# Latent attention in a one-core fused kernel: scores made once and their exponentials transposed, values multiplied 256 wide, the division moved into the pairs

## The chip, the cores and the metric

The kernel runs as one program on one core of a Trainium2 chip. The metric is the device time of one execution in microseconds (us); the figure for a kernel is the median of several runs. The engines of the core work side by side, each on its own instruction stream, and meet through semaphores: TensorE (PE, with its weight loads PEld), VectorE (DVE), ScalarE (ACT), GpSimd (POOL) and SyncE (SP, which issues DMAs here).

## The reference

The whole program is a stack of eight residual blocks over 1024 tokens of 256 channels. The change lies in the first, a causal latent attention of 16 heads. Cut to what matters:

```python
q  = rmsnorm(x @ Wq_a, q_norm_w) @ Wq_b          # 16 heads: 128 plain + 64 rotated channels
kv = rmsnorm(x @ Wkv_a, kv_norm_w) @ Wkv_b       # latent of 64 channels, then 16 heads of keys and values
qf, kf = concat(q_pass, rope(q_rot)), concat(k_pass, rope(k_rot))
scores = where(causal, einsum('bqhd,bkhd->bhqk', qf, kf) * scale, -inf)
p = softmax(scores)                              # over the keys
o = einsum('bhqk,bkhd->bqhd', p, v).reshape(B, T, 16 * 128) @ Wo
x = x + o
```

The kernel folds the key half of `Wkv_b` into the queries and its value half into `Wo`. So keys and values of all heads are the one latent of 64 channels (with 64 rotated channels beside it for the scores), and every head works with 128-channel queries against the same keys.

## The kernel before

All arrays live in SBUF in tiles of 128 tokens; eight tiles make the sequence. The first attention has three stages: `latent_projections` (L136 on), `latent_heads` (L725 to L882) and `latent_output` (L885 to L981). After them come experts, a plain attention, experts again, a 16-head attention, and three more blocks, which the change leaves alone.

`latent_heads` goes over eight pairs of heads (`double_pairs`, L714: two pairs written out, a loop over four, two written out). The order on each engine is fixed by the order of the code, and each engine waits in that order. In a pair there are four units (head, block of four query tiles). For every unit the scores are made twice. First `scores` (L520 on) makes them with the queries on the partitions, in one float32r product (L763) and a causal addition (L529); DVE takes the row maxima (L613) and puts their negatives on diagonals (L625, `diag`). Then `transposed` (L533 on) makes them with the keys on the partitions, at full precision, as three float32r products of high and low halves (`split3`, L66 to L68), a product that adds the negative maximum by `ones` times `diag` (L544), and the causal addition (L546). ACT takes the exponential out of PSUM into `p` (L591). `values` (L550 on) multiplies each 128x128 block of `p`, as the stationary operand in plain float32, by the 64 latent channels and a column of ones (L556), so the row sums come as a 65th column; DVE copies the result (L633) to `g.u`. The fractions `AHEAD` and `BEHIND` (L466) place the next unit's scores and the unit before's values between the transposed scores.

The queries of the next pair are made from weights that SP loads (L752, L753), by four matmuls in plain float32 a half (L778, L779), split by ACT and DVE (L815, L840); POOL splits the rotated rows (L871, L876). SP also loads the expert weights `w1` (L756) during the heads, into `g.space`.

`latent_output` takes one token tile at a time: DVE's reciprocal of the row sums (L964) and their product (L968), eight transposes (L935), copies by ACT (L954) and DVE (L977), eight products with `g.wvo` (L943), the addition to `X` (L973). ACT and DVE split `w1` into halves beside it (L956, L980), POOL splits `w2` (L921, L923).

Of the kernel before, what the change touches and what calls it, by code (L numbers as in the profile page):

```python
# [723 lines left out]

def latent_heads(nc, g, dram):  # L725

    with ExitStack() as ctx:
# [7 lines left out]
        waiter = b.sb("waiter", [1, 1])  # L737
# [6 lines left out]
        rope_lo = b.sem("rope_lo")  # L744
        block = ctx.enter_context(nc.Block())

        @block.sync
        def _(sp):
            def load(p, first):
                if not first:  # L750
                    sp.wait_ge(qabs_done, 2 * p)
                sp.dma_start(wq0[:], g.wq[:, ds(p, 1), 0:P].squeeze(1)).then_inc(wq_loaded, 16)  # L752
                sp.dma_start(wq1[:], g.wq[0:QR1, ds(p, 1), P:2 * P].squeeze(1)).then_inc(wq_loaded, 16)  # L753
# [3 lines left out]
            with sp.Fori(2, NP) as p:  # L757
                load(p, False)

        @block.tensor  # L760
        def _(pe):
            def product(pe, out, s, head, q, k0, k1, stop):
                return pe.matmul(out, q_h[:, s, head, q * P:(q + 1) * P], g.kt_h[:, head, k0 * P:k1 * P],  # L763
                                 start=True, stop=stop)

            def product_t(pe, out, s, head, k, q0, q1):
                keys, cols = slice(k * P, (k + 1) * P), slice(q0 * P, q1 * P)
                split3(pe, out, (g.kt_h[:, head, keys], g.kt_l[:, head, keys]),
                       (q_h[:, s, head, cols], q_l[:, s, head, cols]), True, False)
# [11 lines left out]
            def queries_ready(p, halves=2):  # L781
                pe.wait_ge(q_hi, 4 * p + 2 * halves)
                pe.wait_ge(q_lo, 4 * p + 2 * halves)
                pe.wait_ge(rope_hi, 2 * p + 2)
                pe.wait_ge(rope_lo, 2 * p + 2)

            def pair(n, s, first, last):
                for u in range(att.NU):
                    if u == att.NU - 1 and not last:
                        queries_ready(n + 1)  # L790
                    extra = (lambda: queries(n + 1, u // 2, False)) if u % 2 == 0 and not last else None
                    att.tensor_step(pe, n, s, u, product, product_t, lambda s, head, k: g.vext[:, k, :],
                                    not first, not last, first, extra)
# [3 lines left out]
            pe.wait_ge(att.ones_done, 1)  # L797
            queries_ready(0, 1)
            for i in range(len(att.S_JOBS[0])):
                att.scores(pe, 0, 0, 0, i, product, True)  # L800
            queries(0, 1, True)
            queries_ready(0)
            double_pairs(pe, pair)
            for j in range(4):
                att.values(pe, NP - 1, 1, att.NU - 1, j, lambda s, head, k: g.vext[:, k, :], False)

        @block.scalar
        def _(act):
            def high(p, s, half, first):
                if half == 0 and not first:  # L810

                    act.wait_ge(att.trans_done, att.NTR * (p - 1))
                cols = slice(half * 512, (half + 1) * 512)
                act.wait_ge(qabs_done, 2 * p + half + 1)
                act.activation(q_h[KL:P, s, 0, cols], ps_q[KL:P, :], ACT.Copy,  # L815
                               scale=g.kvw_s[KL:P, 0:1]).then_inc(q_hi, 1)
                act.activation(q_h[0:KL, s, 1, cols], ps_q[0:KL, :], ACT.Copy,
                               scale=g.kvw_s[0:KL, 0:1]).then_inc(q_hi, 1)

            def pair(n, s, first, last):  # L820
                for u in range(att.NU):
                    jobs = len(att.T_JOBS[u])
                    for i in range(jobs):
                        if i == jobs - 2 and u % 2 == 0 and not last:
                            high(n + 1, 1 - s, u // 2, first)
                        att.exponential(act, n, u, i, first)

            for head, rows in ((0, slice(0, DR)), (1, slice(DR, P))):
                act.activation(q_h[rows, 0, head, :], g.qrt[rows, 0, :], ACT.Copy).then_inc(rope_hi, 1)
            act.wait_ge(g.kvw_scaled, 1)  # L830
            for half in range(2):
                high(0, 0, half, True)
            double_pairs(act, pair)

        @block.vector
        def _(v):
            def low(p, s, half):
                cols = slice(half * 512, (half + 1) * 512)
                v.wait_ge(q_hi, 4 * p + 2 * half + 2)
                v.scalar_tensor_tensor(q_l[KL:P, s, 0, cols], ps_q[KL:P, :], g.kvw_s[KL:P, 0:1],  # L840
                                       q_h[KL:P, s, 0, cols].bitcast(F32), ALU.mult, ALU.subtract).then_inc(q_lo, 1)
                v.scalar_tensor_tensor(q_l[0:KL, s, 1, cols], ps_q[0:KL, :], g.kvw_s[0:KL, 0:1],  # L842
                                       q_h[0:KL, s, 1, cols].bitcast(F32), ALU.mult, ALU.subtract).then_inc(q_lo, 1)

            def out(n, head, q0):
                return g.u[:, q0:q0 + 4, ds(2 * n + head, 1), :].squeeze(2)

            def pair(n, s, first, last):
                for u in range(att.NU):
                    att.vector_step(v, n, u, out, not first, not last, first)  # L850
                    if u % 2 == 0 and not last:
                        low(n + 1, 1 - s, u // 2)
            att.make_ones(v)
            v.wait_ge(rope_hi, 2)
            for head, rows in ((0, slice(0, DR)), (1, slice(DR, P))):
                v.tensor_tensor(q_l[rows, 0, head, :], g.qrt[rows, 0, :], q_h[rows, 0, head, :].bitcast(F32),
                                ALU.subtract).then_inc(rope_lo, 1)
            low(0, 0, 0)
            att.maxima(v, 0, 0, True)
            low(0, 0, 1)  # L860
            double_pairs(v, pair)
            att.vector_end(v, NP - 1, out)

        @block.gpsimd
        def _(pool):
            def rope_rows(p, s, first):
                if not first:
                    pool.wait_ge(att.trans_done, att.NTR * (p - 1))
                    pool.tensor_tensor(waiter[:], g.neg_half[0:1, 0:1], g.neg_half[0:1, 0:1], ALU.add)
                for head, rows in ((0, slice(0, DR)), (1, slice(DR, P))):  # L870
                    pool.tensor_copy(q_h[rows, s, head, :], g.qrt[rows, ds(p, 1), :].squeeze(1)).then_inc(rope_hi, 1)  # L871

# [1634 lines left out]
```

## Time and profile before

| what | value |
|---|---|
| median of 3 runs | 1523.37 us (1520.31 to 1526.06) |
| profiled execution | 1520.59 us, of which span 1518.8 us |
| PE, PEld busy | 1359.4 us (90%), 1074.6 us (71%) |
| DVE, ACT, POOL busy | 711.6 (47%), 526.8 (35%), 213.0 us (14%) |
| mean granted clock of TensorE | 0.936 of full |
| pairs of `latent_heads`, 110.5 to 481.7 us | 371.2 us: PE 368.5, DVE 160.2, ACT 113.5, POOL 42.4 |
| `latent_output`, 482.2 to 538.0 us | 55.8 us: PE 43.6, DVE 31.6, ACT 10.8, POOL 12.3 |

The profile is one execution. Matmuls overlap in the pipeline, so the time that one takes from the stream is read from the start of one to the start of the next, not from its duration. A granted clock of 1.00 is the upper of two levels, 2.4 GHz; 0.50 is 1.2 GHz.

### The profile page before, as it was taken

To read this page: it belongs to the slowest core of one execution; us is meant where nothing else is said; L and a number is where in the kernel's file an instruction comes from. 1 tells how busy PE (TensorE), PEld (TensorE's weight loads), DVE (VectorE), ACT (ScalarE), POOL (GpSimd) and SP (SyncE) were. 2 spreads that over 40 slices of the span, in tenths; PEclk is the share of its full clock that TensorE was granted. 3 is DMA by queue.
4 is the path that set the end of the run, shared out by engine and by line. 5 is a ranking of instruction groups with operands and counts; after the bars stand their busy time and mean duration, and the time that the engine had idled before them with its cause. 6 is when DMAs were issued, how large, how long until landed. Compare 5 with 4: busy or idle time off the path is not lost. (4 is left out here: it accounts for less than half of the span.)

```text
span 1518.8 us, 22440 instructions
## 1 busy us (share of the span) xinstructions
PE 1359.4 (90%) x7668; PEld 1074.6 (71%) x7668; DVE 711.6 (47%) x1727; ACT 526.8 (35%) x1093; POOL 213.0 (14%) x233
## 2 busy tenths in 40 slices
PE   6959999999999789988989987699999995986598
PEld 3527887787787689976889986466666663863487
DVE  4744444444442655642346555544444436325431
ACT  3523333332331245532235544243444343222022
POOL 3530111101100200011000000000000006332032
PEclk9969999999998999986999998799999996996799
DMA  4211000000001000000000010211111100000000
GB/s 151 63 47 48 4 1 4 4 3 3 1 1 44 0 29 0 0 1 0 0 21 1 0 50 36 63 32 33 32 32 32 32 7 1 0 25 0 0 1 28
DMA packets 27347, 31.41 MB, mean 21 GB/s; under 512 B 18656, under 2 KB 22096, under 8 KB 26512
## 3 DMA queue, kind: packets, MB, share of 16 engines
q1 hardware_dynamic: 26048, 29.53, 6.6%
q10 hardware_dynamic: 1232, 0.98, 0.2%
q8 instruction: 42, 0.69, 0.2%
q14 instruction: 25, 0.20, 0.0%
HBM read 19.17 MB, written 1.05 MB: 13 GB/s over the span
## 5 line engine op out<-in xcount | busy, mean ns | idle before, releaser
L591 ACT ACTIVATE a_p<-a_ps_t 128x512 f32<-128x512 f32 x192 | 94.4, 492 | 228.4 <-PE a_ps_t L546 159.0
L675 PE MATMUL c_ps_u<-g_space,c_v_s 128*128 128x512 f32 (+3 forms) x384 | 147.8, 495 | 0.0
L556 PE MATMUL a_ps_u<-h_vext,a_p 128*128 128x65 f32 x1152 | 147.3, 273 | 0.0
L556 PEld LDWEIGHTS a_ps_u<-h_vext,a_p 128*128 128x128 f32 x1152 | 141.9, 193 | 2.1
L591 ACT ACTIVATE g_space<-c_ps_t 128x512 f32<-128x512 f32 x192 | 92.3, 490 | 146.6 <-PE c_ps_t L546 120.3
L613 DVE TENSOR_REDUCE c_part<-c_ps_s 128x1 f32<-128x512 f32 (+3 forms) x128 | 74.3, 590 | 80.9 <-PE c_ps_s L529 42.9
L613 DVE TENSOR_REDUCE a_part<-a_ps_s 128x1 f32<-128x512 f32 (+3 forms) x128 | 73.8, 590 | 74.8 <-PE a_ps_s L763 46.9
L1719 PE MATMUL c_ps_s<-f_w_l,f_w_h 128*128 128x512 f32 (+1 forms) x192 | 97.2, 509 | 10.1 <-DMA c_v_s<-ch_vh 9.2
L66 PE MATMUL m_ps_b<-m_w_h,m_xt_h 128*128 128x352 f32 (+1 forms) x288 | 99.4, 345 | 2.0 <-DVE m_xt_l L1161 2.0
L68 PE MATMUL m_ps_b<-m_w_h,m_xt_l 128*128 128x352 f32 (+1 forms) x288 | 95.0, 330 | 0.0
L67 PE MATMUL m_ps_b<-m_w_l,m_xt_h 128*128 128x352 f32 (+1 forms) x288 | 94.6, 328 | 0.0
L675 PEld LDWEIGHTS c_ps_u<-g_space,c_v_s 128*128 128x128 f32 x384 | 67.4, 192 | 28.2 <-issue 20.1
L1723 PE MATMUL c_ps_t<-f_w_h,f_w_l 128*128 128x512 f32 x192 | 85.7, 446 | 0.3 <-DVE c_diag L625 0.3
L763 PE MATMUL a_ps_s<-h_kt_h,a_q_h 128*128 128x512 f32 (+1 forms) x192 | 77.6, 418 | 8.4 <-DVE a_q_l L842 3.4
L66 PE MATMUL a_ps_t<-a_q_h,h_kt_h 128*128 128x512 f32 x192 | 76.8, 400 | 0.7 <-DVE a_diag L625 0.7
L1139 ACT ACTIVATE m_silu<-m_ps_b 128x176 f32<-128x176 f32 x144 | 44.0, 317 | 90.8 <-PE m_ps_b L68 89.6
L1173 DVE SCALAR_TENSOR_TENSOR m_hid<-m_ps_b,m_comb,m_silu 128x176 f32<-128x176 f32 x128 | 49.7, 400 | 47.8 <-ACT m_silu L1139 45.6
L544 PE MATMUL c_ps_t<-c_diag,c_ones 128*128 128x512 f32 x192 | 67.1, 350 | 0.0
L544 PE MATMUL a_ps_t<-a_diag,a_ones 128*128 128x512 f32 x192 | 66.8, 348 | 0.0
L67 PE MATMUL a_ps_t<-a_q_l,h_kt_h 128*128 128x512 f32 x192 | 66.7, 347 | 0.0
L68 PE MATMUL a_ps_t<-a_q_h,h_kt_l 128*128 128x512 f32 x192 | 66.4, 346 | 0.0
L66 PE MATMUL m_ps_y<-m_w_h,m_hid_h 128*128 128x256 f32 (+1 forms) x208 | 62.6, 301 | 0.0
(360 smaller groups left out, 3175.0 us busy)
## 6 DMA issues: line engine op xcount, KB each, us to landing
a_wh<-wh SPq DMA_DIRECT2D x8, 576.0 KB, 3.7
f_w_h<-ch_qks SPq DMA_DIRECT2D x16, 256.0 KB, 4.1
f_w_l<-ch_qks SPq DMA_DIRECT2D x8, 512.0 KB, 5.0
g_space<-w SPq DMA_DIRECT2D x1, 3176.0 KB, 10.8
c_w_raw<-w SPq DMA_DIRECT2D x1, 2048.0 KB, 9.6
mr_w_raw<-w SPq DMA_DIRECT2D x1, 1536.0 KB, 7.0
c_v_s<-ch_vh SPq DMA_DIRECT2D x8, 136.0 KB, 5.5
g_X<-x SPq DMA_DIRECT2D x1, 1024.0 KB, 5.0
```

The source lines that it names most:

```text
L66: pe.matmul(out, lh, rh, start=start, stop=False)
L67: pe.matmul(out, lh, rl, start=False, stop=False)
L68: return pe.matmul(out, ll, rh, start=False, stop=stop)
L544: mm = pe.matmul(out, self.ones[:], self.diag[:, u % 2, q0 - 4 * blk:4, :], start=False, stop=not masked)
L556: mm = pe.matmul(self.ps_u[:, u % 2, j * self.width:(j + 1) * self.width], self.p[:, self.p_row[u] + k, j * P:(j + 1) * P], value(s, head, ...
L591: act.activation(self.p[:, self.p_row[u] + k, cols], self.ps_t[:, job % self.SLOTS_T, cols], ACT.Exp).then_inc(self.exp_done, 1)
L613: v.tensor_reduce(out, self.ps_s[:, job % self.SLOTS_S, 0:(k1 - k0) * P], AX, ALU.max, negate=True).then_inc(self.max_done, 1)
L675: mm = pe.matmul(self.ps_u[:, u % 2, q0 * P:4 * P], value(s, head, k), self.p[:, self.p_row[u] + k, q0 * P:4 * P], start=(k == 0), stop=(k ...
L763: return pe.matmul(out, q_h[:, s, head, q * P:(q + 1) * P], g.kt_h[:, head, k0 * P:k1 * P], start=True, stop=stop)
L1173: v.scalar_tensor_tensor(out, up, comb[:, k - 1:k], silu[:, k % 2, :], ALU.mult, ALU.mult).then_inc(hid_done, 1)
L1719: return pe.matmul(out, q_s[:, s, head, q * P:(q + 1) * P], k_s[:, s, k0 * P:k1 * P], start=True, stop=stop)
L1723: pe.matmul(out, k_s[:, s, k * P:(k + 1) * P], q_s[:, s, head, q0 * P:q1 * P], start=True, stop=False)
```

## The change

Scores are now made once, per query tile of 128 (16 tiles in a pair, `LatentTiles`): the three float32r products, with the queries as the stationary operand, over up to 1024 keys, and the causal addition. DVE takes one maximum over the whole row, ACT takes the exponential into `p` with the negative maximum as its bias and sums the row with it (`accum_out`, into `wsum`). TensorE then transposes each 128x128 block of `p`, up to four blocks into one of two PSUM slots; ACT copies the slot out as float32r (`pt_h`), DVE subtracts (`pt_l`). Two neighbouring query tiles together are the moving operand, 256 wide, of the values: stationary is `v3`, the latent's high and low halves side by side (high, low, high, so that each head finds its sum in its own half of the partitions). ACT copies one half of the partitions (`u_corr`), DVE adds the other (`g.ut`, already transposed for the output).

After the last exponential of a pair DVE takes the reciprocals of the 16 row sums. SP stores them into DRAM and loads them back spread over 64 partitions for each head; POOL multiplies a pair's `g.ut` by them during the next pair. `latent_output` then has neither reciprocals nor transposes: eight products a tile, two PSUM buffers. Because `p` now lies in `g.space`, `w1` is loaded in `latent_output`, in eight pieces.

```diff
-        att = CausalHeads(b, g, KL + 1)
+        p = g.space[:, 0:lt.SLOTS_P * T].rearrange("p (s c) -> p s c", s=lt.SLOTS_P)
+        ps_s = b.ps("ps_s", [P, 2, 2, 512])
+        ps_t = b.ps("ps_t", [P, lt.SLOTS_T, 512])
+        ps_u = b.ps("ps_u", [P, 512])
...
+            def spread(n, s, first):
+                sp.wait_ge(rsum_done, n + 1)
+                sp.dma_start(rows_out[ds(n, 1)].squeeze(0).rearrange("h (q p) -> p (h q)", p=P), rsum[:, s],
+                             allow_slow_non_contiguous=True).then_inc(rows_stored, 16)
+                sp.wait_ge(rows_stored, 16 * n + 16)
+                if not first:
+                    sp.wait_ge(divided_done, n)
+                for head, rows in enumerate(HALVES):
+                    sp.dma_start(den[rows, :], rows_out[ds(n, 1), head, :].broadcast_to([KL, T])).then_inc(den_loaded, 16)
+            def pair(n, s, first, last):
+                if not last:
+                    load(n + 1, False)
+                spread(n, s, first)
             load(0, True)
-            load(1, False)
-            sp.dma_start(g.w1_raw, dram["w1"]).then_inc(g.loaded_w1, 16)
...
+            def scores(n, s, i, first):
+                head, q = lt.TILES[i]
+                if not (first and i < 2):
+                    pe.wait_ge(exp_done, NTL * n + i - 1)
+                for bank, (k0, k1) in enumerate(lt.GROUPS[i]):
...
+                    split3(pe, out, (q_h[:, s, head, rows], q_l[:, s, head, rows]),
+                           (g.kt_h[:, head, keys], g.kt_l[:, head, keys]), True, not own)
...
+            def turn(n, i, first):
+                pe.wait_ge(exp_done, NTL * n + i + 1)
+                for j, (k0, k1) in enumerate(lt.GROUPS[i]):
+                    job = lt.g_off[i] + j
+                    if not (first and job < lt.SLOTS_T):
+                        pe.wait_ge(turned_hi, NG * n + job - lt.SLOTS_T + 1)
+                        pe.wait_ge(turned_lo, NG * n + job - lt.SLOTS_T + 1)
...
+            def values(n, u, first):
+                pe.wait_ge(turned_hi, NG * n + lt.g_off[2 * u + 2])
+                pe.wait_ge(turned_lo, NG * n + lt.g_off[2 * u + 2])
+                if not (first and u == 0):
+                    pe.wait_ge(u_kept, NU * n + u)
+                for k in range(q + 2):
+                    cols = slice(0 if k <= q else P, 2 * P)
+                    for part in (pt_h, pt_l):
+                        mm = pe.matmul(ps_u[:, cols], v3[:, k, head:head + 2, :], part[:, lt.row(u) + k, cols],
...
+                for i in range(NTL):
+                    if i + 2 < NTL:
+                        scores(n, s, i + 2, first)
...
+                    turn(n, i, first)
+                    if i % 2 == 0:
+                        if i > 0:
+                            values(n, i // 2 - 1, first)
...
+                    if i in (3, 8) and not last:
+                        queries(n + 1, i // 8, False)
...
+                act.activation(p[:, i % lt.SLOTS_P, 0:(q + 1) * P],
+                               ps_s[:, i % 2].rearrange("p a c -> p (a c)")[:, 0:(q + 1) * P], ACT.Exp,
+                               bias=negmax[:, i % lt.SLOTS_P:i % lt.SLOTS_P + 1],
+                               accum_out=wsum[:, s, i:i + 1]).then_inc(exp_done, 1)
...
             def pair(n, s, first, last):
...
+                    if i + 2 < NTL:
+                        maximum(n, i + 2)
...
+                    low_part(n, i)
+                    if i % 2 and i > 1:
+                        joined(n, i // 2 - 1)
...
+                    if i == NTL - 2:
+                        reciprocals(n, s, first)
...
+            def divided(n, s):
+                pool.wait_ge(den_loaded, 32 * n + 32)
+                pool.wait_ge(u_kept, NU * n + NU)
+                settle(s)
+                at = g.ut[:, ds(n, 1), :].squeeze(1)
+                pool.tensor_tensor(at, at, den, ALU.mult).then_inc(divided_done, 1)
...
+            for t in range(NT):
+                sp.dma_start(g.w1_raw[:, :, chunk(t)], dram["w1"][:, :, chunk(t)]).then_inc(w1_loaded[t], 16)
...
+                for n in range(NP):
+                    mm = pe.matmul(ps_y[:, t % 2, 0:D], g.ut[:, n, t * P:(t + 1) * P], g.wvo[:, n, :],
+                                   start=(n == 0), stop=(n == NP - 1))
```

On PE, inside a pair of before: a score tile, two blocks of values (`a_ps_u`) and one transposed score tile with its diagonal (`a_ps_t`) follow each other.

```order
L763 MATMUL a_ps_s<-h_kt_h,a_q_h 128x512
L529 MATMUL a_ps_s<-g_causal,g_ident_b 128x128
L556 MATMUL a_ps_u<-h_vext,a_p 128x65 x2
L66 MATMUL a_ps_t<-a_q_h,h_kt_h 128x512
L67 MATMUL a_ps_t<-a_q_l,h_kt_h 128x512
L68 MATMUL a_ps_t<-a_q_h,h_kt_l 128x512
L544 MATMUL a_ps_t<-a_diag,a_ones 128x512
L546 MATMUL a_ps_t<-g_ident_b,g_causal 128x128
```

On PE now, in the first head of the second pair, at query tiles 5 and 6 of 0 to 7: `a_ps_t` receives transposes of `p` (in `g_space`), six for tile 5 and seven for tile 6. Between them stand only the scores of the second head's first tile; the values of tiles 4 and 5 follow.

```order
L854 MATMUL a_ps_t<-g_ident,g_space 128x128 x6
L66 MATMUL a_ps_s<-h_kt_h,a_q_h 128x128
L67 MATMUL a_ps_s<-h_kt_l,a_q_h 128x128
L68 MATMUL a_ps_s<-h_kt_h,a_q_l 128x128
L843 MATMUL a_ps_s<-g_causal,g_ident_b 128x128
L854 MATMUL a_ps_t<-g_ident,g_space 128x128 x7
L867 MATMUL a_ps_u<-a_pt_h,a_v 128x256
L867 MATMUL a_ps_u<-a_pt_l,a_v 128x256
```

Transposed scores and their diagonals are gone. Transposes have come, which wait for their tile's exponential and for a free slot, and values 256 wide, which wait for both halves of two tiles and for the copy of the values before.

On DVE, in a pair of before: the copy of a unit's result, eight maxima, their join and the diagonals, then the queries' low halves.

```order
L633 COPY a_u<-a_ps_u 128x4x65
L613 TENSOR_REDUCE a_part<-a_ps_s 128x1 x8
L619 TENSOR_REDUCE a_negmax<-a_part 128x4
L625 TENSOR_TENSOR a_diag<-g_ident,a_negmax 128x512
L840 SCALAR_TENSOR_TENSOR a_q_l<-a_ps_q,g_kvw_s,a_q_h 64x512
L842 SCALAR_TENSOR_TENSOR a_q_l<-a_ps_q,g_kvw_s,a_q_h 64x512
```

On DVE now, at the end of a pair (the low part of the pair's tile 14 of 0 to 15 in two groups, the reciprocals, the maximum of the next pair's tile 1, the low part of tile 15, the addition of the values of tiles 12 and 13):

```order
L1009 TENSOR_TENSOR a_pt_l<-a_ps_t,a_pt_h 128x4x128
L1009 TENSOR_TENSOR a_pt_l<-a_ps_t,a_pt_h 128x3x128
L993 RECIPROCAL a_rsum<-a_wsum 128x16
L985 TENSOR_REDUCE a_negmax<-a_ps_s 128x1
L1009 TENSOR_TENSOR a_pt_l<-a_ps_t,a_pt_h 128x4x128 x2
L1000 TENSOR_TENSOR a_u<-a_ps_u,g_space 64x256
```

The maximum of a later tile now stands ahead of the low parts of an earlier one, on the engine that also frees the transposes' slots.

On SP, before, in the first two pairs: the queries' weights of two pairs, then `w1`.

```order
L752 DMA a_wq<-h_wq 128x128
L753 DMA a_wq<-h_wq 64x128
L752 DMA a_wq<-h_wq 128x128
L753 DMA a_wq<-h_wq 64x128
L756 DMA g_space<-w 128x6352
```

On SP now, from the end of the first pair on: the store of the reciprocals (`a_rows`, in DRAM) and its two loads stand ahead of the next queries' weights.

```order
L815 DMA a_rows<-a_rsum 128x16x1
L821 DMA g_space<-a_rows 64x1024 x2
L810 DMA a_wq<-h_wq 128x128
L811 DMA a_wq<-h_wq 64x128
L815 DMA a_rows<-a_rsum 128x16x1
L821 DMA g_space<-a_rows 64x1024 x2
```

The weights of the queries of the pair after next are issued only when the store has landed, and `w1` has left this stage.

## Rows read from the trace of the kernel before

**Rows 1.** Windows: busy us (instructions) by engine, granted clock, DMA share, GB/s

```profile
core 0: us, PE busy (x) PEld busy (x) DVE busy (x) ACT busy (x) POOL busy (x), PEclk, DMA share, GB/s
110.50:481.70 371.20, 368.48 (x2416) 298.93 (x2416) 160.21 (x294) 113.46 (x220) 42.41 (x36) 1.00 0.03 10
482.20:538.00 55.80, 43.60 (x192) 35.80 (x192) 31.59 (x40) 10.82 (x16) 12.30 (x4) 0.85 0.09 29
```

**Rows 2.** Waits from 150 to 430 us: who waited for whom, us, times, longest

```profile
PEld a_ps_s L763 <- DVE a_part L613: 4.7, 12, 0.4
```

**Rows 3.** Timeline of PE in one pair: start us, duration us, instruction

```profile
201.52 0.39 PE L67 MATMUL a_ps_t<-a_q_l,h_kt_h 128*128 128x512 f32 x1
201.75 0.39 PE L68 MATMUL a_ps_t<-a_q_h,h_kt_l 128*128 128x512 f32 x1
...
205.79 1.08 PE L778 MATMUL a_ps_q<-h_qat,a_wq 128*128 128x512 f32 x2
...
207.85 0.50 PE L763 MATMUL a_ps_s<-h_kt_h,a_q_h 128*128 128x512 f32 x1
...
210.00 0.28 PE L67 MATMUL a_ps_t<-a_q_l,h_kt_h 128*128 128x256 f32 x1
210.12 0.28 PE L68 MATMUL a_ps_t<-a_q_h,h_kt_l 128*128 128x256 f32 x1
...
212.51 1.95 PE L556 MATMUL a_ps_u<-h_vext,a_p 128*128 128x65 f32 x16
214.27 0.31 PE L763 MATMUL a_ps_s<-h_kt_h,a_q_h 128*128 128x128 f32 x1
```

**Rows 4.** Timeline of PE in the later 16-head attention: transposes in a row

```profile
929.04 1.97 PE L1581 MATMUL c_ps_t<-g_ident,c_st 128*128 128x128 f32 x16 [1.57 <-DVE c_st L1659]
```

**Rows 5.** Windows of that attention, columns as in group 1

```profile
925.00:935.00 10.00, 6.86 (x47) 5.87 (x46) 6.64 (x15) 5.45 (x12) 0.70 (x2) 1.00 0.00 1
```

**Rows 6.** Groups by line and shape, 90 to 482 us: busy us, mean ns

```profile
L591 ACT ACTIVATE a_p<-a_ps_t 128x512 f32<-128x512 f32 x96 | 57.5, 599 | 108.1 <-PE a_ps_t L544 69.3 <-PE a_ps_t L546 38.8
L613 DVE TENSOR_REDUCE a_part<-a_ps_s 128x1 f32<-128x512 f32 x80 | 55.2, 692 | 60.7 <-PE a_ps_s L763 46.9 <-PE a_ps_s L529 13.9
...
L817 ACT ACTIVATE a_q_h<-a_ps_q,g_kvw_s 64x512 fp32r<-64x512 f32 x16 | 10.9, 682 | 0.4
...
L591 ACT ACTIVATE a_p<-a_ps_t 128x128 f32<-128x128 f32 x32 | 8.9, 278 | 42.2 <-PE a_ps_t L546 42.0
...
L613 DVE TENSOR_REDUCE a_part<-a_ps_s 128x1 f32<-128x128 f32 x16 | 4.7, 292 | 7.9 <-PE a_ps_s L529 7.9
```

**Rows 7.** Groups by line and shape, 0 to 92 us

```profile
L287 ACT ACTIVATION_READ_ACCUMULATOR a_square<-a_ps_a 128x1 f32 x8 | 1.6, 194 | 0.0
```

**Rows 8.** DMA issues, whole trace: KB each, median us from issue to landing

```profile
f_w_h<-ch_qks SPq DMA_DIRECT2D x16, 256.0 KB, 4.1
...
g_space<-w SPq DMA_DIRECT2D x1, 3176.0 KB, 10.8
...
mr_w_raw<-w SPq DMA_DIRECT2D x1, 1536.0 KB, 7.0
c_v_s<-ch_vh SPq DMA_DIRECT2D x8, 136.0 KB, 5.5
...
a_wq<-h_wq SPq DMA_DIRECT2D x8, 64.0 KB, 1.8
```

**Rows 9.** Timeline of the output stage: start us, duration us, instruction

```profile
486.87 6.56 PE L943 MATMUL a_ps_y<-a_wvo,a_ut 128*128 128x256 f32 x16 [0.88 <-DVE a_ut L977]
...
492.87 6.68 POOL L923 TENSOR_TENSOR m_w_l<-mr_w_raw,m_w_h 128x3072 fp32r<-128x3072 f32 x1
...
495.14 3.69 PE L943 MATMUL a_ps_y<-a_wvo,a_ut 128*128 128x256 f32 x16 [0.83 <-ACT a_ut L954]
495.73 4.66 DVE L980 TENSOR_TENSOR m_w_l<-g_space,m_w_h 128x794 fp32r<-128x794 f32 x1 [0.69 <-ACT m_w_h L956]
```

**Rows 10.** Timeline near 85 us: a POOL product over 1024 columns

```profile
85.27 2.35 POOL L441 TENSOR_TENSOR a_u<-a_u,w_sin_q 128x1024 f32<-128x1024 f32 x1 [3.46 <-ACT a_u L329]
```

More of the change, by code:

```diff
@@ L754, in _ @@
             load(0, True)
-            load(1, False)
-            sp.dma_start(g.w1_raw, dram["w1"]).then_inc(g.loaded_w1, 16)
-            with sp.Fori(2, NP) as p:
-                load(p, False)
+            double_pairs(sp, pair)
         @block.tensor
         def _(pe):
-            def product(pe, out, s, head, q, k0, k1, stop):
-                return pe.matmul(out, q_h[:, s, head, q * P:(q + 1) * P], g.kt_h[:, head, k0 * P:k1 * P],
-                                 start=True, stop=stop)
@@ L779, in queries, with queries_ready @@
                 pe.matmul(ps_q[:], wq1[:], g.qat1[:, cols], start=False, stop=True).then_inc(qabs_done, 1)
[L781 to L785, printed above, removed]
-            def pair(n, s, first, last):
[L788 to L793, printed above, removed]
+            def queries_ready(n):
+                pe.wait_ge(q_lo, 4 * n + 4)
+                pe.wait_ge(rope_lo, 2 * n + 2)
@@ L810, in high, with result @@
+            def result(n, u, first):
+                head, _ = lt.TILES[2 * u]
+                act.wait_ge(value_done, NU * n + u + 1)
+                if not (first and u < 2):
+                    act.wait_ge(u_kept, NU * n + u - 1)
+                act.activation(u_corr[HALVES[head], u % 2, :], ps_u[HALVES[1 - head], 0:2 * P], ACT.Copy).then_inc(u_copied, 1)
+            def high(n, s, half, first):
                 if half == 0 and not first:
-                    act.wait_ge(att.trans_done, att.NTR * (p - 1))
+                    act.wait_ge(scores_done, NTL * (n - 1))
@@ L830, in _ @@
+            for head in range(2):
+                act.activation(q_h[HALVES[head], 0, head, :], g.qrt[HALVES[head], 0, :], ACT.Copy).then_inc(rope_hi, 1)
             act.wait_ge(g.kvw_scaled, 1)
@@ L832, in _ @@
                 high(0, 0, half, True)
+            act.wait_ge(g.vext_done, NT)
+            for part in (0, 2):
+                act.activation(v3[:, :, part, :], g.vext[:, :, 0:KL], ACT.Copy).then_inc(v_split, 1)
+            for i in range(2):
+                exponential(0, 0, i, True)
             double_pairs(act, pair)
+            result(NP - 1, NU - 1, False)
         @block.vector
         def _(v):
-            def low(p, s, half):
-                cols = slice(half * 512, (half + 1) * 512)
[L839 to L843, printed above, removed]
@@ L845, in out, with maximum @@
-            def out(n, head, q0):
-                return g.u[:, q0:q0 + 4, ds(2 * n + head, 1), :].squeeze(2)
-            def pair(n, s, first, last):
[L849 to L853, printed above, removed]
+            def maximum(n, i):
+                _, q = lt.TILES[i]
+                v.wait_ge(scores_done, NTL * n + i + 1)
+                v.tensor_reduce(negmax[:, i % lt.SLOTS_P:i % lt.SLOTS_P + 1],
+                                ps_s[:, i % 2].rearrange("p a c -> p (a c)")[:, 0:(q + 1) * P], AX, ALU.max,
+                                negate=True).then_inc(max_done, 1)
@@ L854, in _ @@
             v.wait_ge(rope_hi, 2)
-            for head, rows in ((0, slice(0, DR)), (1, slice(DR, P))):
+            for head in range(2):
+                rows = HALVES[head]
                 v.tensor_tensor(q_l[rows, 0, head, :], g.qrt[rows, 0, :], q_h[rows, 0, head, :].bitcast(F32),
                                 ALU.subtract).then_inc(rope_lo, 1)
-            low(0, 0, 0)
-            att.maxima(v, 0, 0, True)
-            low(0, 0, 1)
+            for half in range(2):
+                low(0, 0, half)
@@ L878, in _, with pair @@
+            def pair(n, s, first, last):
+                if not last:
+                    for step in range(4):
+                        rope_rows(n + 1, 1 - s, step, first)
+                if not first:
+                    divided(n - 1, 1 - s)
             pool.wait_ge(rope_lo, 2)
-            rope_rows(1, 1, True)
-            with pool.Fori(1, NP // 2) as j:
-                for s in range(2):
-                    rope_rows(2 * j + s, s, False)
+            double_pairs(pool, pair)
+            divided(NP - 1, 1)
```

292 lines of the change are left out of this document (188 added, 104 removed).

## The prediction

> **What bounds the kernel now.** I read the stretch of the pairs first, in the view by windows [rows 1]: TensorE is busy 368.5 of 371.2 us at the full granted clock, DVE 160.2, ACT 113.5. That is 46.4 us a pair, 20.0 of it DVE and 14.2 ACT. The list of waits says who gives way: of TensorE's own waits there on another engine the longest is 4.7 us in twelve times [rows 2]; the others wait for TensorE. So a pair costs what TensorE's stream costs, and the timeline prices it, from start to start [rows 3]: a float32r product 512 wide 0.23 us (201.52 to 201.75), one 256 wide 0.12 (210.00 to 210.12), a record of the old values 0.11 (16 from 212.51 to 214.27), the queries of half a pair 2.06 (205.79 to 207.85). A 128-wide product I take as 0.12 like the 256-wide one, a 384-wide one as 0.17, between.
>
> The sum proves the prices. A head has twelve score pieces (six of 512, two each of 384, 256, 128): 2.2 us for one pass. Transposed scores are four passes and eight causal additions at 0.12, 9.8; the first scores one pass and eight additions, 3.2; values 72 records, 7.9; queries 2.1. That is 23.0 a head and 46.0 a pair, against 46.4 measured.
>
> The output stage is another matter: PE 43.6, DVE 31.6 of 55.8 us at a mean clock of 0.85 [rows 1], a serial chain in every token tile.
>
> **The change, TensorE.** Per head now: three score passes and eight additions, 7.6 us; 36 transposes, 4.4 (16 in a row took 1.97, 0.123 each [rows 4]); values 40 products of at most 256 columns, 4.8; queries 2.1. Together 18.9 a head, 37.8 a pair. Against 46.0 this frees 8.2 us a pair, 66 us in all, if nothing else is late.
>
> **DVE and ACT.** From the 512- and 128-wide rows [rows 6] a DVE operation costs 0.16 us and 0.133 per 128 columns, an ACT one 0.17 and 0.107. A pair has 72 blocks of 128. DVE: maxima 72 x 0.133 + 16 x 0.16 = 12.1, low parts 72 x 0.133 + 24 x 0.16 = 13.4, eight additions of 256 columns 3.4, the queries' low parts about 2.8 (as ACT's four at 0.68): 31.7 us. ACT: exponentials 7.7 + 16 x (0.17 + 0.08 for a per-partition operand, the copy with one at 0.682 less the one without at 0.599 [rows 6], + 0.19 for reading the sum [rows 7]) = 14.7, high parts 7.7 + 24 x 0.17 = 11.8, copies of values 3.1, queries 2.7: 32.3 us. So three engines carry 37.8, 31.7 and 32.3 us in place of 46.4, 20.0 and 14.2. TensorE is still the longest, but the others no longer have room to be early, and two PSUM slots tie them in a ring.
>
> Two waits of TensorE follow from the written order. First, the transposes of tile 6 need the slot of tile 5's first group, whose low part stands on DVE behind the maximum of tile 7. After tile 7's scores that takes 1.22 (1024 columns) and 0.69; with two handovers, 2.1. TensorE has tile 5's transposes and the next head's first scores, 1.2: idle 0.9. Second, the values of tiles 6 and 7 need ACT's two copies (0.6 each), DVE's last low part (0.69), and the addition of the values before (0.43), since there is one value buffer: 2.3 after the last transpose. TensorE has the scores of tile 2 and one transpose, 0.8: idle 1.5. That is 2.4 a head, 4.8 a pair: 42.6 us. Elsewhere the larger next scores hide the handover. Against 46.4 this is 3.8 a pair, **-30 us**. The bounds are no idle time (-69) and twice as much (+8).
>
> **Start and end of the pairs.** The values' halves are made ahead of the first scores now, two ACT copies and one DVE operation of 512 columns; I take +1 (0 to 2). At the end the spreading is bare: store, load, and POOL's product of 1024 columns (2.35 [rows 10]). The load is 256 KB a head, 4.1 for its like [rows 8]. No row shows the store, 8 KB in 2048 pieces of 4 bytes into DRAM. Bounds are the queries' weights, 1.8, and `c_v_s`, 2048 pieces of 68 bytes, 5.5 [rows 8]; I take 5, near the row with as many pieces. So 11.5 us after the reciprocals, when tile 7's transposes, handover, last values and their addition (0.9 + 1.9 + 1.9 + 0.8) need 5.5: **+6** (3 to 8).
>
> A rule speaks against the store: the Trainium skill (DMA: Bandwidth & Descriptors, Rules for kernel authors) says that a non-contiguous last dimension becomes one descriptor per element. By it the sum is as above; were a partition's 16 sums one piece, as in the 1.8 us row, the end would be 3 us shorter.
>
> **The store between pairs.** On SP the next queries' weights now wait behind store and loads, and TensorE waits in order for them, with all scores, transposes and values behind. They land about 5 + 4.1 = 9.1 us after the reciprocals. Until those queries TensorE has tile 7's transposes 0.9, the step of tile 0 with the idle time and the values of 6 and 7 (4.2), tile 1 (1.1), tile 2 (2.0), tile 3 (1.7): 9.9. Hidden, with 0.8 to spare: 0 (up to +12, two microseconds in six pairs). POOL's product lies beside the next pair; POOL has 42.4 of 371.2 us now [rows 1].
>
> **Output stage.** Reciprocals, products, 64 transposes and their copies go. What is left is eight tiles of 16 records on TensorE. One took 3.69 us at the full clock and 6.56 at the lower one [rows 9]; with 3.5 for tiles in a row and 3 more for the first, which comes after idle time, 31. `w1` now loads here: 10.8 us, then `w2` 7.0 [rows 8], then POOL's 12.3 [rows 1]: 30, just under it. While POOL multiplied for 6.68 us, DVE's like operation took 4.66 instead of about 1 [rows 9]; that will meet one piece again, and two buffers hide part: +2. So 33 for 55.8, **-23** (-16 to -28).
>
> **Sum** against the profiled 1520.6 us: -30 + 1 + 6 - 23 = -46, 1475 us. The median of the runs is 2.8 above that execution, so such a shift is within what separates single runs; I forecast 1474 for the median, as the idle time above counts no overlap of neighbouring instructions on ACT.
>
> **Rivals.**
> - *The waits vanish.* Overlap on ACT and DVE closes both gaps and TensorE's 37.8 us rule. For it: both engines have 5 to 6 us a pair left. Against: the order, which no spare time changes. Six tenths to all of the 38 us gone: 1474 - 31 = 1443.
> - *The ring binds.* Small tiles at a head's start are all latency, and each maximum, exponential, copy and subtraction adds a handover; idle time 8 us a pair: 1474 + 26 = 1500.
> - *The store holds the queries* (slower). Its place is SP's queue, its price one microsecond in six pairs and at the end, seven for each one beyond 5.8. The gain of 49 is gone at 12.8 us; from 14 on the kernel is slower by over 0.5%, at 16 it takes 1545. Against: that is 2.5 times the row with as many pieces; for: no row writes 4 bytes to DRAM.
> - *The clock falls.* Its mean was 0.85 where TensorE had gaps [rows 1], and one tile then took 6.56 for 3.69. If half of a pair's stream ran at 1.2 GHz, 19 us a pair: about 1625. Against: after 1.57 us of idle time, with 16 transposes in a row, the clock stayed at 1.00 [rows 4, 5]. The Trainium skill (TensorE: Matmul & The Clock Gate, Part 4: PE-mode transpose) says that transposes don't count as work for the clock; by that this rival would be likely, but those rows disagree, for transposes amid products.
>
> **How the numbers follow.** The forecast (idle time 3 to 7 us a pair) 0.5, between 1459 and 1490; vanishing waits 0.2; the ring 0.15; between it and no change 0.06; the store 0.06; the clock 0.03. 0.5% is 7.6 us, about what a measurement here can tell from no change; the first three are below that: faster 0.85, same 0.06, slower 0.09. Range: from full vanishing of the waits with the small output stage to the ring, 1437 to 1508.
>
> **What would show it.** Right: about 42 us from one pair's first scores to the next at clock 1.00; TensorE waiting for DVE's low parts and additions near tiles 6, 7 and 0; DVE and ACT busy three quarters; POOL the last at the end of the pairs; an output stage of 31 to 35 us. Wrong: TensorE waiting for `a_wq` (the store), a clock below 0.95 in the pairs, a pair above 45 or below 39, or waits of TensorE on exponentials.

## The result, and the profile after

The changed kernel takes 1589.72 us (median of four runs, 1587.96 to 1591.74) against 1523.32 before (1520.31 to 1526.06): a ratio of 1.0437, 95% interval 1.0412 to 1.0462. It is slower by 66 us where 49 less were forecast. The profiled execution has a span of 1586.6 us, 67.8 above before.

Three stretches hold all of it. The first scores come at 111.9 us (110.5 before, +1.4). The heads end at 574.7, so they take 462.8 us for the 371.2 of [rows 1], +91.6. The output stage takes 31.0 for 55.8, -24.8. By windows, of the changed kernel: a whole pair (from one store of the reciprocals to the next, "store to store" below), three pieces of the next pair, the last pair (which has no queries to make), and the output stage.

```profile
core 0: us, PE busy (x) PEld busy (x) DVE busy (x) ACT busy (x) POOL busy (x), PEclk, DMA share, GB/s
161.90:221.30 59.40, 44.17 (x251) 34.23 (x248) 30.04 (x53) 28.73 (x68) 10.51 (x15) 0.86 0.06 11
221.30:236.90 15.60, 8.64 (x61) 7.10 (x60) 7.84 (x14) 7.64 (x19) 3.81 (x7) 0.95 0.21 40
236.90:245.40 8.50, 8.50 (x21) 4.90 (x22) 1.09 (x1) 0.84 (x3) 2.19 (x1) 0.50 0.01 2
266.50:269.95 3.45, 3.43 (x16) 3.05 (x16) 1.32 (x3) 0.89 (x2) 0.00 (x0) 0.55 0.02 5
518.50:556.80 38.30, 33.41 (x238) 28.48 (x236) 26.85 (x48) 25.77 (x62) 2.51 (x2) 1.00 0.08 15
575.00:606.00 31.00, 30.40 (x128) 26.05 (x128) 14.58 (x16) 6.93 (x8) 12.61 (x4) 0.92 0.47 158
```

A pair takes 59.4 us in place of 46.4. The last one, without queries, takes 38.3 at clock 1.00. It also lacks the first two score tiles of a next pair, 0.9 us; with these and the 4.2 us that the queries were priced at it would take 43.4, near the forecast of 42.6. So the loss is tied to the queries. The list of TensorE's waits over the six middle pairs (161.9 to 518.5 us; us in total, times, longest) says how; before, no wait of TensorE for another engine came to more than 4.7 us in all [rows 2].

```profile
engine line waited for: us in total, times, longest us
PE a_ps_q L877 <- DMA a_wq<-h_wq: 36.9, 6, 6.4
PE a_ps_t L854 <- DVE a_pt_l L1009: 27.2, 30, 2.1
PE a_ps_u L867 <- DVE a_u L1000: 23.2, 12, 3.2
PE a_ps_u L867 <- ACT a_pt_h L932: 3.3, 6, 0.6
```

Per pair TensorE waits 6.15 us for the queries' weights and 8.95 for DVE and ACT (4.8 was forecast), and it is busy 44.2 where its work was priced at 37.8: 6.4 more, by the lower clock (the run with the pieces kept, below, does the same work in 37.8 at clock 1.00). 37.8 + 6.15 + 8.95 + 6.4 = 59.3, the pair.

What keeps the weights is seen on SP (start, duration, DMA) after the second pair:

```profile
221.31 0.40 SPq L815 DMA_DIRECT2D a_rows<-a_rsum  x1
231.76 1.12 SPq L821 DMA_DIRECT2D g_space<-a_rows  x2
233.21 0.53 SPq L810 DMA_DIRECT2D a_wq<-h_wq  x1
```

The spread loads are issued 10.45 us after the store, since SP waits for its end; the eight waits are 81.2 us in all, 10.15 each. In the DMA view of 221.31 to 225.5 us (tenths busy in 40 slices of 0.105 us) the store's packets, 2064 by that view, are gone early:

```profile
DMA  0000000003877777777771000000000000000000
```

They move between 222.3 and 223.6 us. Some 8 us more pass before SP goes on. The Trainium skill (DMA: Bandwidth & Descriptors, Anatomy of one DMA), writing of DMAs that GpSimd issues, says that the semaphore is raised only once the target memory has confirmed the last byte, and puts the fixed cost at about 2 us. These rows, of a DMA that SP issues, fit that order of events and not that size; the confirmation itself stands in no row.

On TensorE (start, duration, instruction, idle time before it and what ended it) the first half of the queries and what follows, then the second half:

```profile
236.90 2.07 PE L877 MATMUL a_ps_q<-h_qat,a_wq 128*128 128x512 f32 x2 [5.75 <-DMA a_wq<-h_wq]
238.90 2.07 PE L878 MATMUL a_ps_q<-h_qat,a_wq 64*128 64x512 f32 x2
...
258.68 1.07 PE L877 MATMUL a_ps_q<-h_qat,a_wq 128*128 128x512 f32 x2
259.69 1.12 PE L878 MATMUL a_ps_q<-h_qat,a_wq 64*128 64x512 f32 x2
...
266.52 0.58 PE L867 MATMUL a_ps_u<-a_pt_h,a_v 128*128 128x256 f32 x1 [3.13 <-DVE a_u L1000]
```

After 5.75 us of idle time the same four matmuls take 4.0 us instead of 2.06, and the window above shows 8.5 us at clock 0.50, which is 1.2 GHz. The second half runs at the full clock, but TensorE then stops for 3.13 us, and 3.45 us at a mean of 0.55 follow. This second stop was not in the forecast at all. DVE shows where it comes from: it ran dry while TensorE made the queries, then had their low parts ahead of the addition that TensorE needed.

```profile
261.81 0.69 DVE L985 TENSOR_REDUCE a_negmax<-a_ps_s 128x1 f32<-128x512 f32 x1 [4.46 <-PE a_ps_s L843]
264.27 1.53 DVE L1017 SCALAR_TENSOR_TENSOR a_q_l<-a_ps_q,g_kvw_s,a_q_h 64x512 fp32r<-64x512 f32 x2 [1.77 <-ACT a_q_h L950]
...
266.06 0.41 DVE L1000 TENSOR_TENSOR a_u<-a_ps_u,g_space 64x256 f32 x1
```

At the end of the pairs the same store is bare; in time, SP and POOL:

```profile
556.84 0.39 SPq L815 DMA_DIRECT2D a_rows<-a_rsum  x1
567.62 1.11 SPq L821 DMA_DIRECT2D g_space<-a_rows  x2
...
572.37 2.33 POOL L1066 TENSOR_TENSOR a_u<-a_u,g_space 128x1024 f32<-128x1024 f32 x1
```

### The profile page after: what moved, and what is told of

It is laid out like the page before. It is cut to its first block and busy times, and to the rows that moved or that the text cites. A ratio compares the mean times of both kernels' runs of the same rounds, so it can differ in the third digit from the quotient of the medians.

```text
span 1586.6 us, 22425 instructions
## 1 busy us (share of the span) xinstructions
PE 1321.1 (83%) x7156; PEld 1035.9 (65%) x7156; DVE 769.1 (48%) x1823; ACT 638.2 (40%) x1407; POOL 240.1 (15%) x292
## 5 line engine op out<-in xcount | busy, mean ns | idle before, releaser
L985 DVE TENSOR_REDUCE a_negmax<-a_ps_s 128x1 f32<-128x128 f32 (+7 forms) x128 | 96.4, 753 | 155.9 <-PE a_ps_s L843 154.2
L932 ACT ACTIVATE a_pt_h<-a_ps_t 128x512 fp32r<-128x512 f32 (+1 forms) x192 | 86.9, 487 | 186.5 <-PE a_ps_t L854 185.4
L854 PE MATMUL a_ps_t<-g_ident,g_space 128*128 128x128 f32 x576 | 92.5, 292 | 34.8 <-DVE a_pt_l L1009 34.8
L867 PE MATMUL a_ps_u<-a_pt_h,a_v 128*128 128x256 f32 x320 | 88.2, 306 | 34.8 <-DVE a_u L1000 29.9
L1009 DVE TENSOR_TENSOR a_pt_l<-a_ps_t,a_pt_h 128x512 fp32r<-128x512 f32 (+1 forms) x192 | 100.4, 551 | 27.8 <-ACT a_pt_h L932 25.0
L920 ACT ACTIVATE g_space<-a_ps_s,a_negmax 128x128 f32<-128x128 f32 (+7 forms) x128 | 94.7, 740 | 31.1 <-DVE a_negmax L985 29.4
L854 PEld LDWEIGHTS a_ps_t<-g_ident,g_space 128*128 128x128 f32 x576 | 67.7, 152 | 39.1 <-issue 25.9
L867 PE MATMUL a_ps_u<-a_pt_l,a_v 128*128 128x256 f32 x320 | 81.4, 298 | 0.0
L68 PE MATMUL a_ps_s<-h_kt_h,a_q_l 128*128 128x512 f32 (+1 forms) x192 | 72.9, 380 | 0.0
L67 PE MATMUL a_ps_s<-h_kt_l,a_q_h 128*128 128x512 f32 (+1 forms) x192 | 72.9, 380 | 0.0
```

Of the source, the lines that this page charges most:

```text
L67: pe.matmul(out, lh, rl, start=False, stop=False)
L68: return pe.matmul(out, ll, rh, start=False, stop=stop)
L854: mm = pe.transpose(ps_t[:, job % lt.SLOTS_T, (k - k0) * P:(k - k0 + 1) * P], p[:, i % lt.SLOTS_P, k * P:(k + 1) * P], g.ident[:])
L867: mm = pe.matmul(ps_u[:, cols], v3[:, k, head:head + 2, :], part[:, lt.row(u) + k, cols], start=(k == 0 and part is pt_h), stop=(k == q + ...
L920: act.activation(p[:, i % lt.SLOTS_P, 0:(q + 1) * P], ps_s[:, i % 2].rearrange("p a c -> p (a c)")[:, 0:(q + 1) * P], ACT.Exp, bias=negmax ...
L932: act.activation(pt_h[:, lt.row(u) + k0:lt.row(u) + k1, i % 2 * P:(i % 2 + 1) * P], ps_t[:, job % lt.SLOTS_T, 0:(k1 - k0) * P].rearrange(" ...
```

## The experiments

The kernel before took 1522.68 us beside the first four runs below, 1520.86 beside the work in place of the idle time, the queries at TensorE's own waits and the three stores, and 1523.63 beside the last two. Intervals are of the ratio to before, 95%; "less" and "more" are against the changed kernel. `...` marks a cut.

**Load ahead of the store.** SP fetches a pair's weights one pair earlier:

```
-                if not last:
-                    load(n + 1, False)
+                if not (isinstance(n, int) and n + 2 >= NP):
+                    load(n + 2, False)
                 spread(n, s, first)
             load(0, True)
+            load(1, False)
```

> Only SP's order is changed: the queries' weights of a pair are loaded one pair earlier, ahead of the store. Theory A (the store is acknowledged 10.6 us after its issue, so the weights come 6.1 us late in each of six pairs, and the clock is at 1.2 GHz for 8.5 us behind that idle time, 4.2 us): both go, 59.5 - 10.3 = 49.2 us a pair, 1590 - 62 = 1528 us. Rival B (the clock falls by itself in this mix of transposes and products): only the wait goes, 53.4 us a pair and 1553 us. Rival C (TensorE's ring with DVE and ACT sets the pace and takes up what the wait leaves): 1580 to 1590 us. The last store still stands bare at the end of the pairs.

1537.69 us (1.0063 to 1.0121): 52 us less than the changed kernel, where A gave 62, B 37 and C 0 to 10. The wait for weights is gone from the list, and store to store is 51.2 us. By windows (columns as above), one pair and three pieces of it:

```profile
213.86:265.06 51.20, 42.43 (x253) 34.54 (x252) 30.18 (x54) 29.01 (x68) 10.70 (x15) 0.90 0.06 13
230.00:234.20 4.20, 1.78 (x11) 1.57 (x11) 4.05 (x7) 2.16 (x6) 1.49 (x1) 0.81 0.00 0
234.20:238.60 4.40, 4.38 (x21) 4.40 (x22) 1.88 (x5) 2.50 (x6) 0.00 (x0) 0.50 0.01 2
251.90:255.40 3.50, 3.44 (x17) 3.07 (x18) 2.16 (x4) 1.08 (x3) 0.00 (x0) 0.67 0.02 5
```

TensorE now stands 2.02 and 0.41 us behind the first half's queries (DVE is busy 4.05 of 4.20 there), and the 4.4 us after that are at 1.2 GHz; the second stop is as before (3.13). In both kernels the stretches at 1.2 GHz stand behind the long stops, so A holds in its mechanism and not in its whole size.

**The queries' copies later.** ACT's high parts go behind the step's exponential, DVE's low parts behind the addition:

```
-                    if i in (4, 9) and not last:
-                        high(n + 1, 1 - s, i // 9, first)
                     if i + 2 < NTL:
                         exponential(n, s, i + 2, first)
                     elif not last:
                         exponential(n + 1, 1 - s, i + 2 - NTL, False)
+                    if i in (4, 9) and not last:
+                        high(n + 1, 1 - s, i // 9, first)
...
-                    if i in (4, 9) and not last:
-                        low(n + 1, 1 - s, i // 9)
                     low_part(n, i)
                     if i % 2 and i > 1:
...
                         joined(n - 1, NU - 1)
+                    if i in (4, 9) and not last:
+                        low(n + 1, 1 - s, i // 9)
```

> Only the queries' copies are moved: ACT's two high parts behind the exponential of their step, DVE's two low parts behind the small tile's low part and the addition of the values. The weights stay late. Theory A: the second stop of each pair (TensorE waits 3.1 us for the addition that stands behind DVE's 1.53 us of queries' low parts and ACT's 1.39 us, then runs some 3 us at 1.2 GHz) goes: -4.7 us in seven pairs, 1557 us. Rival (the addition is late by the ring's own latency at small tiles, whatever stands ahead): 1585 to 1590 us.

1587.14 us (1.0382 to 1.0472): 3 less, so A (1557) is wrong. The rival's time came, 1585 to 1590, but not its reason, since the addition's wait did go. The waits (160 to 518 us) tell why:

```profile
PE a_ps_q L877 <- DMA a_wq<-h_wq: 37.6, 6, 6.6
PE a_ps_t L854 <- DVE a_pt_l L1009: 29.5, 24, 3.2
PE a_ps_s L66 <- ACT g_space L920: 15.6, 6, 2.6
PE a_ps_u L867 <- DVE a_u L1000: 4.2, 6, 0.8
...
```

The wait for the addition fell from 23.2 to 4.2, and 15.6 us for exponentials came in its place, 2.6 a pair: the copies (1.39 us on ACT, 1.53 on DVE) only hold up another link of the ring.

**Both moves.** The early load and the later copies together.

> The two moves together. Theory A: the sum of both, 59.5 - 10.3 - 4.7 = 44.5 us a pair, near the 42.6 that the ring was priced at; 1590 - 62 - 33 = 1495 us, and a granted clock of 1.00 all through the pairs. Rival B (the clock falls by itself): clock below 0.95 in the pairs and 1520 us or more. Rival C (the ring): 1560 us or more.

1525.34 us (0.9991 to 1.0031), level with before; 49.5 a pair, clock 0.93 in the pair read. A (1495, clock 1.00) is wrong, C too, and the numbers are those of rival B: below 0.95 and 1520 or more. B's reason, a clock that falls by itself, is another matter. In the pair read the clock is at 0.99 to 1.00 except in two stretches, 0.58 (231 to 235 us) and 0.57 (251 to 255), and ahead of each stands a stop:

```profile
231.65 1.73 PE L855 MATMUL a_ps_t<-g_ident,g_space 128*128 128x128 f32 x7 [3.15 <-DVE a_pt_l L1010]
...
250.08 0.50 PE L66 MATMUL a_ps_s<-h_kt_h,a_q_h 128*128 128x512 f32 x1 [2.59 <-ACT g_space L921]
```

The last runs below, whose pairs hold the same work without such stops at clock 1.00, decide against B. TensorE waits for DVE and ACT as long as with the early load alone, 8.9 us a pair for 9.0; so the early load gave its part, and the copies only moved the waits (12 us).

**The store in rows.** One transpose, one DVE copy, and a store of 16 rows of 512 bytes:

```
-                sp.dma_start(rows_out[ds(n, 1)].squeeze(0).rearrange("h (q p) -> p (h q)", p=P), rsum[:, s],
-                             allow_slow_non_contiguous=True).then_inc(rows_stored, 16)
...
+                sp.dma_start(rows_out[ds(n, 1)].squeeze(0).rearrange("h (q p) -> (h q) p", p=P),
+                             rturn[:]).then_inc(rows_stored, 16)
...
+                pe.transpose(ps_q[0:NTL, 0:P], rsum[:, s, :], g.ident[:]).then_inc(r_turned, 1)
...
+                v.tensor_copy(rturn[:], ps_q[0:NTL, 0:P]).then_inc(r_copied, 1)
```

> Only the store is changed: the reciprocals (128 x 16) are turned by one transpose, copied once by DVE, and stored as 16 rows of 512 bytes in place of 2048 pieces of 4; the load order is that of the changed kernel. Theory A (the pieces are what the store costs): it is acknowledged in 2 to 3 us, the weights come 7 to 8 us earlier and are in time, so -62 us as with the early load, another -8 at the bare end, +0.3 us a pair for the transpose and the copy: 1522 us. Rival D (any write to DRAM that is waited for takes about 10 us): nothing goes, 1590 us.

1531.83 us (1.003 to 1.0089), 58 less; A gave 68 less, D none. On SP:

```profile
216.90 0.34 SPq L818 DMA_DIRECT2D a_rows<-g_space  x1
218.27 1.12 SPq L824 DMA_DIRECT2D g_space<-a_rows  x2
219.71 0.53 SPq L813 DMA_DIRECT2D a_wq<-h_wq  x1
```

1.37 us for 10.45 (seven of the eight take 1.36 to 1.40, one 2.98), and the load order of the changed kernel then does no harm: one wait of 0.5 us for weights is left. The same 2.02 us stop behind the queries as with the early load keeps it from A's full size.

**Work in place of the idle time.** In front of the late queries TensorE makes something of no use, once as products, once as transposes:

```
+                    if i == 3 and not (first or last):
+                        pe.wait_ge(q_lo, 4 * n + 4)
+                        for _ in range(26):
+                            pe.matmul(ps_q[:], q_h[:, s, 0, 0:P], g.kt_h[:, 0, 0:512], start=True, stop=True)
```

> The late load stays, but TensorE does not idle in front of the queries: 26 float32r products 512 wide (6.0 us at the full clock) into the queries' own bank, whose result is overwritten. Theory A (the clock falls because of the idle time): the 8.5 us behind it run at the full clock, -4.2 us in six pairs, 1565 us. Rival B (the clock falls by the mix of work, or the wait for the weights costs all of it): 1585 to 1592 us.

> The same with 48 transposes (5.9 us) in place of the 26 products. If transposes keep the clock up as products do, 1565 us as with the products; if they do not count as work, the 8.5 us behind them run at 1.2 GHz as in the changed kernel, and the time is 1585 to 1592 us.

1575.53 (1.0296 to 1.0411) and 1577.59 us (1.0308 to 1.0431), 14 and 12 less where A gave 25 and B next to nothing; the difference of the two is within their runs. First the products, then the transposes:

```profile
229.26 6.32 PE L901 MATMUL a_ps_q<-h_kt_h,a_q_h 128*128 128x512 f32 x26
235.79 1.12 PE L877 MATMUL a_ps_q<-h_qat,a_wq 128*128 128x512 f32 x2 [0.21 <-DMA a_wq<-h_wq]
...
244.43 0.85 PE L854 MATMUL a_ps_t<-g_ident,g_space 128*128 128x128 f32 x6 [2.02 <-DVE a_pt_l L1013]
...
246.56 1.73 PE L854 MATMUL a_ps_t<-g_ident,g_space 128*128 128x128 f32 x7 [0.90 <-DVE a_pt_l L1013]
```

```profile
230.23 5.40 PE L902 MATMUL a_ps_q<-g_ident 128*128 128x128 f32 x48
236.24 1.12 PE L877 MATMUL a_ps_q<-h_qat,a_wq 128*128 128x512 f32 x2 [0.60 <-DMA a_wq<-h_wq]
```

Behind either the queries run at the full clock, 1.12 us for 2.07: the fall came from the idle time, as A says. Nearly half of the gain is lost again, because the clock now falls behind the stops of 2.02 and 0.90 us that follow (0.50 from 246.5 to 250 us; seven transposes 1.73 us for 0.95). The Trainium skill (TensorE: Matmul & The Clock Gate, Part 4: PE-mode transpose) has it that transposes don't count as work for the clock. Here 48 in a row kept it up as 26 products did (granted clock 1.00 through them and through the queries behind, 230.2 to 238.5 us), so the trace disagrees.

**The queries at TensorE's own waits.** Early load and rows as above; TensorE makes the halves before the transposes of tiles 0 and 7, and ACT and DVE copy them at the end of steps 0 and 8:

```
+                    if i in (0, 7) and not last:
+                        queries(n + 1, i // 7, False)
                     turn(n, i, first)
                     ...
-                    if i in (3, 8) and not last:
-                        queries(n + 1, i // 8, False)
```

> Early load, the store in rows, and the queries moved: TensorE computes one half before the transposes of tile 0 and the other before those of tile 7 (where the last pair, which has no queries, shows it idle 1.1 and 1.0 us), ACT and DVE copy them at the end of steps 0 and 8, before DVE's idle time of about 2 us at tile 3's maximum. Theory A (the queries' place makes the second stop and the clock's falls): no stop above 2 us, clock 1.00, 40 to 42.5 us a pair, and with 8 us less at the end 1455 to 1475 us. Rival (the queries stop the ring wherever they stand, since DVE and ACT run dry while TensorE computes them): 48 us a pair or more, 1515 us or more.

1476.40 us (0.9641 to 0.9757): 3% faster than before, 1.4 us above A's range and far from the rival's 1515. By windows, a whole pair, 42.8 us at the full clock:

```profile
199.76:242.54 42.78, 37.86 (x253) 30.30 (x251) 30.07 (x55) 29.06 (x69) 10.69 (x15) 1.00 0.06 16
```

**The pieces kept.** The same with the changed kernel's store:

> The early load and the moved queries, with the changed kernel's own store of 2048 adjacent pieces. Theory A: with nothing of TensorE's behind it in SP's queue the store costs only the bare end of the pairs, 9.0 us (10.4 for 1.4), less a transpose and a copy of some 0.3 us a pair: 1476 + 7 = 1483 us. Rival (pieces in flight also slow others' work beside them): 1490 us or more.

1480.32 us (0.9691 to 0.9766), as A says within 3 us. Store to store is 42.6 us, though each store still takes 10.5 to 11.3. One pair:

```profile
200.66:243.35 42.69, 37.77 (x253) 30.27 (x252) 29.88 (x54) 28.86 (x68) 10.73 (x15) 1.00 0.08 16
```

With nothing of TensorE's behind it, the store costs its bare end alone: the last store is issued at 451.6 us, with the rows at 451.4, and from there to the end of POOL's product it is 17.6 us for 8.4. The two medians are less far apart, 4 us; 1.6 of the difference are the output stage (30.9 us for 32.5), the rest was not followed.

**What a piece costs.** Two kernels in which SP waits in turn for stores of the same sums:

> Both moves of the third run, and SP waits in turn for three stores of the same 8 KB: in 2048 pieces of 4 bytes that lie 64 bytes apart in DRAM, in 128 pieces of 64 bytes, and as the changed kernel has it (2048 adjacent pieces of 4 bytes). Theory (the number of pieces is the price): about 10.6, 2 to 3, and 10.6 us. Rival (adjacent pieces hold one another up): 3 to 5, 2 to 3 and 10.6 us. The time itself is of no interest; the loads start some 13 us later.

> Both moves of the third run, and SP waits in turn for five stores of 2048 pieces of 4 bytes, the pieces 8, 16, 32 and 512 bytes apart in DRAM, and then the changed kernel's own (adjacent). The run with three stores gave 10.4 to 11.0 us adjacent and 4.0 to 4.4 us at 64 bytes. Theory 1 (pieces within one block of 64 bytes hold one another up, so the time goes by how many share a block, 16 when adjacent): 8, 4, 2 and 1 a block give times falling from about 7 us at 8 bytes to 5 at 32 and 4.2 at 512. Theory 2 (only exact neighbours, or pairs, matter): 4 to 5 us from 8 bytes on. The time itself is of no interest, since the loads come later.

First 64 bytes apart, whole 64 bytes, adjacent; then 8, 16, 32, 512 bytes apart and adjacent. (The neighbour of a piece comes from the next partition; a partition's own 16 pieces lie 512 bytes apart in the adjacent store.) Each row's start less the one before is a store's time:

```profile
211.18 0.38 SPq L819 DMA_DIRECT2D a_spaced<-a_rsum  x1
215.24 0.34 SPq L822 DMA_DIRECT2D a_packed<-a_rsum  x1
216.67 0.38 SPq L824 DMA_DIRECT2D a_rows<-a_rsum  x1
227.61 1.12 SPq L830 DMA_DIRECT2D g_space<-a_rows  x2
```

```profile
356.77 0.37 SPq L823 DMA_DIRECT2D a_far<-a_rsum  x1
364.06 0.36 SPq L826 DMA_DIRECT2D a_far<-a_rsum  x1
370.26 0.36 SPq L829 DMA_DIRECT2D a_far<-a_rsum  x1
374.58 0.36 SPq L832 DMA_DIRECT2D a_far<-a_rsum  x1
378.48 0.39 SPq L835 DMA_DIRECT2D a_rows<-a_rsum  x1
389.23 1.24 SPq L841 DMA_DIRECT2D g_space<-a_rows  x2
```

The number of pieces alone is not the price: 2048 of them take 3.9 us at 512 bytes apart, 4.1 at 64, 4.3 at 32, 6.2 at 16, 7.3 at 8 and 10.8 to 10.9 adjacent, and 128 pieces of 64 bytes take 1.4. Over the eight stores of each kind it is 3.6 to 4.3, 4.0 to 4.4, 4.2 to 5.2, 5.4 to 6.4, 7.2 to 8.1 and 10.4 to 11.5; of the 64-byte ones six take 1.4 to 1.6 and two 2.5 and 2.7. So in the first kernel the count is refuted and the rival holds, and the times fall with the distance as theory 1 has it. Its reason, a block of 64 bytes, is not shown: 32, 64 and 512 bytes apart hardly differ.

The packets do not make the difference. In the first kernel those of the store 64 bytes apart move from 0.9 to 2.2 us after its issue, and SP goes on 1.9 us later; those of the adjacent one move from 0.9 to 2.3, and SP goes on 8.7 us later.

## Why the prediction was wrong

- **The store, the step that failed.** "I take 5, near the row with as many pieces" and "Hidden, with 0.8 to spare: 0". It takes 10.45 to 11.0 us. The nearest row, `c_v_s` [rows 8], has as many pieces but reads them and writes SBUF; spread out in DRAM they take about 4 us, so the count was rightly priced and adjacency not at all. The early load, which takes the store from in front of the weights, gave 52 us back. The cover of 9.9 us was right: 221.31 to the last instruction before the queries, at 231.15, is 9.8.
- **The rival that came true was under-priced.** "The store holds the queries" had the right place, but its price was the wait alone: at 10.6 us it gave 1474 + 7 x 4.8 = 1508. By the traces the six waits cost 6.15 us each, 37 us, and the clock behind them some 4.2 each, 25 more. The rival on the clock was kept apart from it, when one brings on the other. "After 1.57 us of idle time the clock stayed at 1.00" was true of its row [rows 4, 5] and no cover for 5.75.
- **The queries' place, not seen at all.** TensorE's waits on DVE and ACT came to 8.95 us a pair, not 4.8. The two I named were right: the last pair, without queries, has them (0.99 and 1.34 us ahead of the transposes that I put at 0.9, 1.23 and 1.09 round the values that I put at 1.5). I priced the queries as busy time on three engines. Two microseconds of TensorE run DVE and ACT dry, and then their copies stand in the ring one after the other. That is 4.2 us a pair of waits and part of the clock's loss; moving them took 57 us off the early load's time (1537.69 to 1480.32). With the early load and the moved queries the kernel is 6 us above the forecast of 1474.
- **The ring and TensorE's stream held.** 37.8 us of stream and 42.6 a pair, "about 42 us at clock 1.00", are 37.8 busy and 42.6 from store to store with the pieces kept and the queries moved; there TensorE waits 29.9 us in six pairs, 5.0 each. DVE's 31.7 and ACT's 32.3 were 29.9 and 28.9 in that kernel.
- **Start, end, output stage.** +1.4 for +1. From the last store to the end of POOL's product 17.9 us for 11.5, and 5.8 of the 6.4 too many are the store's. The output stage 31.0 for 33; "that will meet one piece again" is a DVE row of 4.96 us (at 598.92, 0.98 elsewhere) beside POOL's 7.30, which the second buffer hid: TensorE is busy 30.4 of the 31.0 us.
- **The sum.** The pairs were to bring -30 + 1 + 6 and brought +93. Six pairs at 16.8 us above 42.6 are 101, the end 6.4 more than forecast, and the rest is about 8. Half of that lies in the first pair, which has the stops behind its queries too (2.08, 0.79 and 3.23 us): 50.0 us from the first scores to the store, 46.1 with the pieces kept and the queries moved. The other 4 I can't place.
- **The range.** Its ends are not the sums that its words give: all waits gone and the small output stage is 1474 - 38 - 5 = 1431, not 1437, and the ring is 1500, not 1508. Neither would have reached 1590.

Left open: what the 8 us behind the packets of neighbouring 4-byte writes are (the trace shows no event there; that memory is slow to confirm them is a guess), and how the 4.2 us of the queries' waits divide between TensorE's two microseconds and the copies, which were moved together.

## What to carry to other kernels

Before a transfer is put into a queue, ask who stands behind it there and what the longest plausible time does to them; then take the harmless order (fetch first, store after), which here cost nothing and was worth 52 us. Price a wait of TensorE together with the clock behind it. And work that is small on every engine can still stop a tight ring: put it where the engine that makes it waits anyway, and its copies where the copying engines are idle.

## What the runs showed that was not expected

A store of 8 KB in 4-byte pieces took 3.9 us at 512 bytes apart and 10.8 adjacent; as 128 pieces of 64 bytes it took 1.4. The packets of the adjacent store and of the one 64 bytes apart (4.06 us) were through 2.2 and 2.3 us after the issue, so the difference lies behind them. TensorE ran on at 1.2 GHz for 8.5 us after 5.75 us of idle time, and for 4.4 us after two stops of 2.02 and 0.41; a stop of 2.59 us alone was followed by a stretch at a mean of 0.57, while stops up to 1.3 us in the last pair left the clock at 1.00. The length of a stop does not settle it by itself: ahead of the very last values TensorE stops for 2.09 us in the changed kernel and 2.10 with the pieces kept, and they run at 0.53 there and at 1.00 here.
